# Attention scores: heads with 128 or 256 columns share one matmul, and the second layout keeps the keys in the array

## The edit

A unit now takes four heads where a head has 128 or 256 columns and two heads otherwise: 6 units a layout and group in place of 8. Heads share a matmul of up to 512 columns. In the second layout the keys of all four heads (`kt_`) are the weights, and the shifted queries, spread by four DMAs into a block diagonal `qp`, are moved; before, each head's `kp` was the weights and `qt2` was moved. `kp` has two buffers in place of four, `kt_` four in place of two, and the items' times are set anew.

```diff
+Q_UNITS = ((0, (0, 1, 2, 3)), (1, (0, 1, 2, 3)), (2, (0, 1)), (2, (2, 3)), (3, (0, 1)), (3, (2, 3)))
+K_UNITS = ((0, (0, 1)), (0, (2, 3)), (1, (0, 1)), (1, (2, 3)), (2, (0, 1, 2, 3)), (3, (0, 1, 2, 3)))
+LAST_OF = (1, 3, 4, 5)
...
-        for i in range(8):
-            yield 8 * g + i, ("q", g, i)
-            yield 8 * g + i + 12.3, ("k", g, i)
+        for i in range(6):
+            yield 8 * g + (0, 0.9, 2.4, 3.6, 4.9, 6.4)[i], ("q", g, i)
+            yield 8 * g + (0, 1.5, 3.0, 4.25, 5.5, 7.0)[i] + 12.6, ("k", g, i)
         for kt in range(NT):
             yield 8 * g + 2 * kt + 14.9, ("m", g, kt)
             yield 8 * g + 2 * kt + 16.9, ("pv", g, kt)
-        yield 8 * g - 11.2, ("K", g, 0)
+        yield 8 * g - 8.9, ("K", g, 0)
         yield 8 * g - 4.8, ("Q", g, 0)
         yield 8 * g + 9.6, ("Z", g, 0)
...
+def by_head(pair, heads, w):
+    if len(heads) == 2:
+        return pair[:, :, 0:w]
+    flat = pair.rearrange("p b k -> p (b k)")[:, 0:4 * w]
+    return flat.rearrange("p (h k) -> p h k", h=4)
...
                     sp.wait_ge(B_me, B_ROUNDS.passed("misc", it, item in EARLY, kind, g, 0))
+                    if kind == "K":
+                        sp.sem_inc(turns, 1)
+                        sp.wait_ge(B_s1, B_ROUNDS.passed("q", it, item in EARLY, "q", g - 2, 5))
                     for r in range(G):
                         rows = slice(SL * r, SL * r + SL)
-                        sp.dma_start(kp[rows, g % NG, r, :].bitcast(F32), kt_[rows, g % 2, :].bitcast(F32)
-                                     ).then_inc(B_kp[g % NG], 16)
+                        if kind == "K":
+                            sp.dma_start(kp[rows, g % 2, r, :].bitcast(F32), kt_[rows, g % NG, :].bitcast(F32)
+                                         ).then_inc(B_kp[g % 2], 16)
+                        else:
+                            sp.dma_start(qp[rows, g % 2, r, :].bitcast(F32), qt2[rows, g % 2, :].bitcast(F32)
+                                         ).then_inc(B_qp[g % 2], 16)
...
                 def scores_q(item):
                     _, g, i = item
-                    qt, hp = divmod(i, 2)
-                    ring = free_banks(item)
+                    qt, heads = Q_UNITS[i]
+                    pair = banks2[free_banks(item)]
...
-                    for h in range(2):
-                        dst = banks2[ring][:, h, 0:(qt + 1) * P]
-                        t_.matmul(dst, qt1[:, g % 2, qt * P:(qt + 1) * P], kp[:, g % NG, 2 * hp + h, 0:(qt + 1) * P],
+                    w = (qt + 1) * P
+                    each = min(len(heads), T // w)
+                    for n in range(len(heads) // each):
+                        h0 = heads[0] + n * each
+                        dst = pair[:, n, 0:each * w].rearrange("p (h k) -> p h k", h=each)
+                        t_.matmul(dst, qt1[:, g % 2, qt * P:(qt + 1) * P], kp[:, g % 2, h0:h0 + each, 0:w],
                                   start=True, stop=False)
-                        ins = t_.matmul(banks2[ring][:, h, qt * P:(qt + 1) * P], identb[:], mask_q[:],
+                        ins = t_.matmul(dst[:, :, qt * P:w], identb[:], mask_q[:].unsqueeze(1).broadcast_to([P, each, P]),
                                         start=False, stop=True)
                     ins.then_inc(B_s1, 1)
...
                 def scores_k(item):
                     _, g, i = item
-                    kt, hp = divmod(i, 2)
-                    ring = free_banks(item)
+                    kt, heads = K_UNITS[i]
+                    pair = banks2[free_banks(item)]
                     if i == 0:
-                        pe.wait_ge(B_me, B_ROUNDS.passed("misc", it, item in EARLY, "Z", g, 0))
-                    for h in range(2):
-                        dst = banks2[ring][:, h, 0:T - kt * P]
-                        ins = t_.matmul(dst, kp[:, g % NG, 2 * hp + h, kt * P:(kt + 1) * P], qt2[:, g % 2, kt * P:T],
+                        pe.wait_ge(B_qp[g % 2], 64 * B_ROUNDS.passed(f"Z{g % 2}", it, item in EARLY, "Z", g, 0))
+                    w = T - kt * P
+                    each = min(len(heads), T // w)
+                    for n in range(len(heads) // each):
+                        h0 = heads[0] + n * each
+                        ins = t_.matmul(pair[:, n, 0:each * w].rearrange("p (h q) -> p h q", h=each),
+                                        kt_[:, g % NG, kt * P:(kt + 1) * P], qp[:, g % 2, h0:h0 + each, kt * P:T],
                                         start=True, stop=True)
                     ins.then_inc(B_s2, 1)
```

More of the change, by code:

```diff
@@ L176 @@
     "m": lambda x: x[0] == "m", "pv": lambda x: x[0] == "pv", "ot": lambda x: x[0] == "pv" and x[2] == NT - 1,
-    "rows": lambda x: x[0] == "q" and x[2] == 7, "misc": lambda x: x[0] in "KQZOAW",
-    "K0": lambda x: x[0] == "K" and x[1] % NG == 0, "K1": lambda x: x[0] == "K" and x[1] % NG == 1,
-    "K2": lambda x: x[0] == "K" and x[1] % NG == 2, "K3": lambda x: x[0] == "K" and x[1] % NG == 3})
+    "rows": lambda x: x[0] == "q" and x[2] == 5, "misc": lambda x: x[0] in "KQZOAW",
+    "Z0": lambda x: x[0] == "Z" and x[1] % 2 == 0, "Z1": lambda x: x[0] == "Z" and x[1] % 2 == 1,
+    "K0": lambda x: x[0] == "K" and x[1] % 2 == 0, "K1": lambda x: x[0] == "K" and x[1] % 2 == 1})
 EARLY = B_ROUNDS.early
@@ L373, in build @@
         vp = Bm("vp", [P, 2, NT, H * SL])
-        kp = Bm("kp", [P, NG, G, T], F32R)
-        kt_ = Bm("kt", [P, 2, T], F32R)
+        kp = Bm("kp", [P, 2, G, T], F32R)
+        qp = Bm("qp", [P, 2, G, T], F32R)
+        kt_ = Bm("kt", [P, NG, T], F32R)
         qt1, qt2 = Bm("qt1", [P, 2, T], F32R), Bm("qt2", [P, 2, T], F32R)
@@ L385, in build @@
         B_mf, B_me = sem("B_misc_full"), sem("B_misc_empty")
-        B_kp = [sem(f"B_kp{i}") for i in range(NG)]
+        B_kp, B_qp = [sem(f"B_kp{i}") for i in range(2)], [sem(f"B_qp{i}") for i in range(2)]
         B_s1, B_mx, B_m = sem("B_scores_q"), sem("B_max"), sem("B_max_in_q")
@@ L537, in _, with spread_heads @@
             sp.wait_ge(B_const, 1)
-            def spread_keys(it, first, last=False):
-                skips = [Skip(B_ROUNDS, sp, B_kp[g], f"K{g}", 64) for g in range(NG)] if first else None
+            def spread_heads(it, first, last=False):
+                skips = {f"{kind}{par}": Skip(B_ROUNDS, sp, sems[par], f"{kind}{par}", 64) for kind, sems in
+                         (("K", B_kp), ("Z", B_qp)) for par in range(2)} if first else None
                 for item in B_ROUNDS.streams["misc"]:
@@ L542, in spread_keys @@
                     kind, g, _ = item
-                    if kind != "K" or (first and item not in EARLY) or (last and item in EARLY):
+                    if kind not in "KZ" or (first and item not in EARLY) or (last and item in EARLY):
                         continue
                     sp.wait_ge(B_me, B_ROUNDS.passed("misc", it, item in EARLY, kind, g, 0))
+                    if kind == "K":
+                        sp.sem_inc(turns, 1)
+                        sp.wait_ge(B_s1, B_ROUNDS.passed("q", it, item in EARLY, "q", g - 2, 5))
@@ L550, in spread_keys @@
                     if first:
-                        skips[g % NG].after(item)
-            spread_keys(-1, True)
+                        skips[f"{kind}{g % 2}"].after(item)
+            spread_heads(-1, True)
             with sp.Fori(0, B // 2 - 1) as it:
[L554 to L557, removed]
+                spread_heads(it, False)
+            spread_heads(B // 2 - 1, False, True)
@@ L558, in _ @@
+            for kind, sems in (("K", B_kp), ("Z", B_qp)):
+                for par in range(2):
+                    names = B_ROUNDS.streams[f"{kind}{par}"]
+                    sp.wait_ge(sems[par], 64 * (len(names) * (B // 2 + 2) - len(EARLY.intersection(names))))
             sp.sem_inc(B_end, 1)
@@ L657, in _ @@
             own.link(g.memset(vp[:].rearrange("p a t (h s) -> p (a t h) s", s=SL)[:, :, HD:HD + 1], 1.0))
+            g.memset(qp[:].bitcast(F32), 0.0)
             g.memset(kp[:].bitcast(F32), 0.0).then_inc(B_const, 1)
@@ L675, in masked @@
                     _, g_, kt = item
-                    pool.wait_ge(B_ex, B_ROUNDS.passed("k", it, item in EARLY, "k", g_, 2 * kt + 1))
+                    pool.wait_ge(B_ex, B_ROUNDS.passed("k", it, item in EARLY, "k", g_, LAST_OF[kt]))
                     pool.sem_inc(turns, 1)
@@ L992, in max_q @@
                     _, g, i = item
-                    qt, hp = divmod(i, 2)
+                    qt, heads = Q_UNITS[i]
                     dve.wait_ge(B_s1, B_ROUNDS.passed("q", it, item in EARLY, "q", g, i))
-                    v.tensor_reduce(mneg[:, g % 2, qt, 2 * hp:2 * hp + 2], banks2[pair_of_banks(item)][:, :, 0:(qt + 1) * P],
+                    v.tensor_reduce(mneg[:, g % 2, qt, heads[0]:heads[-1] + 1],
+                                    by_head(banks2[pair_of_banks(item)], heads, (qt + 1) * P),
                                     X, ALU.max, negate=True).then_inc(B_mx, 1)
@@ L1043, in dve_round @@
```

(27 more changed lines are left out.)

## The computation

```python
def _L0_attn_ref(x, Wk, Wq, Wv, Wo, bo, kln_w, kln_b, qln_w, qln_b):
    ...
    k = _layernorm(k, kln_w, kln_b)
    q = _layernorm(q, qln_w, qln_b)
    dot = jnp.einsum('bqhs,bkhs->bhqk', q, k) * scale
    causal = jnp.tril(jnp.ones((t, t), dtype=bool))
    dot = jnp.where(causal, dot, -jnp.inf)
    attn = jax.nn.softmax(dot, axis=-1)
    out = jnp.einsum('bhqk,bkhs->bqhs', attn, v).reshape(b, t, e)
    return out @ Wo + bo
```

## Baseline

| what | value |
|---|---|
| median of 3 runs | 1397.51 us (1395.35 to 1403.55) |
| the profiled execution | 1401.34 us, span 1399.5 us, mean granted clock 0.887 |
| 500 to 600 us: PE busy | 94.57 us |
| 500 to 600 us: DVE, ACT, GpSimd busy | 58.27, 55.85, 43.96 us |
| 500 to 600 us: granted clock | 0.98 |
| first and last start of the first layout's score matmuls (L1773) | 298.1 and 731.1 us |
| four transposes through bank 6 (L1833) | 0.60 us |
| the four heads' value matmuls (L1801), 512, 384, 256, 128 columns | 1.07, 0.85, 0.64, 0.43 us |
| two second-layout matmuls (L1787), 512 and 128 columns | 0.70 and 0.42 us |
| the projection W, four blocks (L1831) | 1.16 us |

### One profiled run, no edit

The page is one execution under the profiler, slowest core; times in us unless marked ns, Lnnn a source line. Parts: engine busy times, 40 slices in busy tenths (PEclk is TensorE's granted clock), DMA queues, the critical chain, the costliest instruction groups (busy, mean ns, idle before and its releaser), DMA issues.

```text
span 1399.5 us, 22113 instructions
## 1 busy us (share of the span) xinstructions
PE 1066.7 (76%) x6224; PEld 713.0 (51%) x6224; DVE 784.1 (56%) x1731; ACT 583.7 (42%) x1097; POOL 489.6 (35%) x586
## 2 busy tenths in 40 slices
PE   7699998859998998999996888777652114898860
PEld 4355544846565665665653544444441113786750
DVE  6677721336665665565664399999754243433245
ACT  6455544015554554655554645454520011232310
POOL 4100000563542534435211136355315362535350
PEclk9899999979999999999997999999875556988895
DMA  3012113500000000000003920000001001222106
GB/s 112 30 61 90 60 45 105 181 23 24 24 16 19 22 23 17 22 18 18 23 8 64 145 87 0 0 0 0 29 2 34 26 26 66 71 73 63 49 24 180
DMA packets 64145, 65.73 MB, mean 47 GB/s; under 512 B 7587, under 2 KB 53101, under 8 KB 62033
## 3 DMA queue, kind: packets, MB, share of 16 engines
q1 hardware_dynamic: 49488, 53.47, 14.6%
q0 software_dynamic: 4608, 6.61, 1.5%
q10 hardware_dynamic: 9984, 4.80, 1.3%
HBM read 29.90 MB, written 29.43 MB: 42 GB/s over the span
## 4 chain that ended last, share of the span: by engine, by line
PE 40%; DVE 17%; issue 12%; DVEq 3%; ACT 2%; DMA 2%; POOL 2%; POOLq 0%; ACTq 0%; SPq 0%
PE banks L1773 7%; PE banks L1787 6%; PE banks L1801 6%; PE banks L2027 5%; PE banks L2035 5%; PE banks L1833 3%; DVE B_mneg L995 3%; DVE D_gun L1156 2%; PE banks L1775 2%; DVE D_dmx L1112 2%; DVE D_sc L1143 1%; PE banks L1875 1%; DMA F_back<-y_dram 1%; PE banks L1981 1%; POOL rows_dram L820 1%
## 5 line engine op out<-in xcount | busy, mean ns | idle before, releaser
L995 DVE TENSOR_REDUCE B_mneg<-banks 128x2 f32<-128x256 f32 (+3 forms) x256 | 210.5, 825 | 169.2 <-PE banks L1775 160.4
L1462 ACT ACTIVATE B_pt<-banks 128x1024 f32<-128x1024 f32 (+3 forms) x256 | 180.4, 706 | 139.7 <-PE banks L1787 137.2
L679 POOL TENSOR_SCALAR_AFFINE_SELECT B_pt<-B_pt 128x512 f32<-128x512 f32 x128 | 81.5, 637 | 267.1 <-ACT B_pt L1462 265.6
L1773 PE MATMUL banks<-B_kp,B_qt 128*128 128x384 f32 (+3 forms) x512 | 172.5, 398 | 1.0 <-DVE B_mneg L995 0.4
L1787 PE MATMUL banks<-B_qt,B_kp 128*128 128x256 f32 (+3 forms) x512 | 143.6, 363 | 9.7 <-DVE B_mneg L995 6.3
L1773 PEld LDWEIGHTS banks<-B_kp,B_qt 128*128 128x128 f32 x512 | 101.7, 200 | 63.2 <-ACT B_pt L1462 37.9
L837 POOL DMA_INDIRECT y_dram<-F_yo,F_ide x80 | 79.9, 999 | 108.9 <-DVE F_yo L1310 85.5
L1775 PE MATMUL banks<-B_mask_q,B_identb 128*128 128x128 bf16 x512 | 117.1, 234 | 0.0
L1597 ACT ACTIVATE F_gh<-banks 128x512 f32<-128x512 f32 (+1 forms) x96 | 47.6, 528 | 140.2 <-PE banks L2027 110.9
L1801 PE MATMUL banks<-B_pt,B_vp 128*32 128x512 f32 (+3 forms) x1024 | 96.5, 449 | 6.5 <-issue 5.9
L820 POOL DMA_INDIRECT rows_dram<-F_xs,F_rowi x64 | 64.5, 1007 | 82.8 <-issue 59.5
(11 more groups left out here) (273 smaller groups left out, 2243.3 us busy)
## 6 DMA issues: line engine op xcount, KB each, us to landing
comb_dram<-C_comb SPq DMA_DIRECT2D x8, 1024.0 KB, 3.8
C_cst<-comb_dram SPq DMA_DIRECT2D x8, 1024.0 KB, 4.8
B_kp<-B_kt SPq DMA_DIRECT2D x128, 64.0 KB, 2.0
rows_dram<-D_zeros SPq DMA_DIRECT2D x8, 645.0 KB, 19.7
F_xe<-rows_dram SPq DMA_DIRECT2D x8, 645.0 KB, 4.0
C_w<-w_in SPq DMA_DIRECT2D x16, 256.0 KB, 2.9
y_dram<-D_zeros SPq DMA_DIRECT2D x2, 2048.0 KB, 20.4
F_gw<-mw_in SPq DMA_DIRECT2D x16, 256.0 KB
```

What stands on the lines that cost most here:

```text
L679: g.affine_select(out=w, in_=w, compare_op=ALU.is_ge, fill=0.0, base=0, pattern=[[0, G], [1, P]], channel_multiplier=-1).then_inc(B_md, 1)
L995: v.tensor_reduce(mneg[:, g % 2, qt, 2 * hp:2 * hp + 2], banks2[pair_of_banks(item)][:, :, 0:(qt + 1) * P], X, ALU.max, negate=True).then_ ...
L1462: a.activation(pt[:, 2 * hp:2 * hp + 2, PT_AT[kt]:PT_AT[kt] + w], banks2[pair_of_banks(item)][:, :, 0:w], ACT.Exp).then_inc(B_ex, 1)
L1773: t_.matmul(dst, qt1[:, g % 2, qt * P:(qt + 1) * P], kp[:, g % NG, 2 * hp + h, 0:(qt + 1) * P], start=True, stop=False)
```

## Expected

TensorE was taken to set the pace in the attention stage. Gains of 22 us (shared matmuls) and 10 us (fewer handoffs) less 21 us (waiting for the queries' DMAs) gave about 11 us less, 1386 us; range 1362 to 1413 us.

## Measured

Slower: a run takes 0.8% more time than it did.

The changed kernel takes 1410.35 us (median) against 1397.51 us; the ratio to the kernel before is 1.008, with a 95% interval of 1.0061 to 1.010. It is slower by 0.8%, where 1386 us was forecast. The profiled execution has a span of 1404.8 us (before: 1399.5).

The account below looks back on a forecast made before the run.

Parts of the forecast that it names:

- the charge for that wait: Second layout's first matmuls wait for the queries' four DMAs: stall of 0.7 to 1.3 us, charged 0.65 a group, 21 us.
- its way to the other side: Attention stage: full stall of 1.6 us, nothing given back, 51 us against 32, ending at 1417 us; slower had chance 0.28.
- The gain from sharing: TensorE's score matmuls, 11 in place of 16 a layout and group: saves about 0.7 us a group, 22 us.
- The gain from fewer units: Attention stage, 12 handoffs in place of 16 a group, fewer bank waits each: perhaps 0.3 us a group, 10 us.

## Afterwards

### Why the prediction was wrong

**The main cause.** The kernel became slower because the second layout's first matmuls wait, in every group of four heads, for four DMAs that spread the shifted queries: 32 waits, 46.4 us in the trace. The path that they end begins with the transposes of the shifted queries on TensorE (Z), goes on with ACT's copy, and then takes the four issues and the last landing. With Z two items earlier in TensorE's order, and nothing else changed, the waits fell to 5.5 us and the kernel took 1364.15 us, against 1410.35 for the change and 1398.67 for the kernel before beside it. With the path taken out altogether (the second layout then moves constant data) it took 1345.53 us.

**The step that failed: the charge for that wait.** The prediction saw the path and its length: 5.0 to 5.6 us from Z to the data, against 3.9 us of TensorE's work in between, or 4.3 with usual waits. Measured are 5.23 us for the first and 3.57 us for the second, read in the kernel without the path. (By the trace the units in that stretch have 256, 384, 128 and 384 columns a head; the prediction listed a 512-column unit among them, and put the projection W there in every fourth group, where it stands in one of eight.) It forecast a stall of 0.7 to 1.3 us and then charged only 0.65 us a group, 21 us in all, since DVE and ACT would catch up meanwhile and make other waits shorter. That did not happen. The median group is 1.67 us longer in the change than without the path (13.46 against 11.79), all of the difference between 5.23 and 3.57: about 53 us over 32 groups. There was hardly anything to give back: the first layout's weight loads wait as long for ACT in the change (25.5 us) as without the path (26.1 us). And the order on TensorE is fixed, so that it could do nothing else while it stood still.

**What the path's term should have been** follows from the prediction's own numbers: 5.0 to 5.6 less 3.9, times 32, is 35 to 54 us, which with its gains of 32 us makes 1400 to 1419 us. The prediction named this case, a full stall of 1.6 us with nothing given back, as its way to the other side, at 1417 us; the kernel ended at 1410. That the two are so near is in part luck: that case set 51 us against 32, and measured are 65 against 53.

**The gain from sharing was about right, in part by luck.** Forecast were 0.06 us a matmul in either layout, 0.7 us a group. With Z earlier, one matmul per head made the group 0.61 us longer (12.55 against 11.94) and the kernel 20 us slower (1383.9 against 1364.15), where 22 were forecast. But the saving was not equal in both layouts. By the starts of the matmuls, four heads of 256 columns in the second layout take 0.55 us either way, and four of 128 columns 0.47 against 0.31 us. In the first layout, where each head brings a mask matmul with weights of its own, four heads of 128 went from 0.72 to 0.37 us.

**The gain from fewer units was about right too, as far as is known.** Forecast were 0.3 us a group. Without the path the group takes 11.79 us against 12.69 before, 0.90 less; 0.61 of that is the sharing, and the remaining 0.3 is left for fewer units together with the new order and layout. This is a difference of runs; no run took the units back alone.

**What was not forecast at all** lies mostly at the ends of batches. Without the path the kernel is 53 us faster than before, and 32 times 0.90 us are only 29 of them. The two turns of the loop over batches in mid-stage cost 21.42 and 20.48 us a group before, and 14.94 us each without the path, 10 us beyond the 0.90; TensorE's pauses at these turns, shown at the end, are gone. The other batch ends are also cheaper by 1 to 2 us, and the drain behind the last group's key transposes by 6 us (52.1 against 46.1). In the two traces the stage, from the first key transposes to the last projection, is 46.4 us shorter (463.0 against 416.6); what is left of the 53 us lies outside of it, where nothing was changed, and stays open.

The sum thus runs: about 53 us gained by the change without its path, 65 us lost by the path, 12 us slower. Of the 65 us, 53 follow from 1.67 us in 32 groups, though they do not fall evenly: a group with the projection W in the stretch loses 0.66 us, and the four groups in which the clock fell lose 3.1 to 3.9 us each. The rest was not taken apart further.

### What to carry to other kernels

Where engines run a fixed order and one of them sets the pace, charge a new hop with its whole length less the work that stands in its shadow, once per round (here 5.23 less 3.57, and the group grew by 1.67 us). Do not discount it because other engines catch up, unless the trace shows waits that would become shorter. The hop through four DMAs here was as long as all but the last of the issues, plus the landing, plus the transposes and the copy ahead of them: 1.8, 2.0 and about 1.3 us. Put its start as early in the order as its inputs allow before judging the change that brought it: here moving one item by two places turned 0.8% slower into 2.5% faster.

### What was not expected of the hardware

TensorE pauses for 3 us where the loop over batches turns, but only in the kernel before and in those with one matmul per head, which have more instructions. In the kernel before (timeline, "issue" is a wait for nothing that the profile shows):

```profile
544.28 1.15 PE L1801 MATMUL banks<-B_pt,B_vp 128*32 128x512 f32 x8 [2.97 <-issue]
```

and in the changed kernel with one matmul per head:

```profile
560.89 0.77 PE L1821 MATMUL banks<-B_qp,B_kt 128*128 128x384 f32 x2 [3.08 <-issue]
```

Both have two such pauses (2.94 and 2.97; 3.07 and 3.08 us); with Z earlier and one matmul per head there is one, of 2.87 us, and with shared matmuls none. The queue that loads instructions goes the same way. The page's line of it (packets, MB, share of 16 engines) in the kernel before:

```profile
q8 instruction: 39, 0.64, 0.2%
```

and in the changed kernel:

```profile
q8 instruction: 19, 0.31, 0.1%
```

It has 39 packets in the kernels with two pauses, 30 in that with one, 19 in those with none. Between 420 and 640 us the kernel before has 18 of them, the changed kernel one. Each of the five pauses begins where a packet of 16 KB starts on this queue, at 427.4 and 541.3 us in the kernel before. That points to a loop whose code has to be loaded anew at each turn where there is more of it, and TensorE waiting for it; no run tested it, and the trace does not say whose code it was. The Trainium skill ("Advanced Engine Details and Errata", section "ISA Cache") puts the instruction cache of TensorE at 128 KB in lines of 16 KB; 0.64 MB in 39 packets are 16 KB each, which fits the lines, and no run here shows the size of the cache. So merging instructions may gain in a second way, at the turns of a loop.

Such a turn costs more than its pause. In the kernel before, the granted clock stood at half after the first of them (windows view: from and to in us, length, busy us and instructions of TensorE's matmuls, its weight loads, DVE, ACT and GpSimd, then granted clock, DMA share and GB/s):

```profile
429.10:435.90 6.80, 5.53 (x28) 3.57 (x32) 1.74 (x9) 1.19 (x2) 1.29 (x5) 0.50 0.01 2
```

0.50 is the lower level, 1.2 GHz. After the second it did so for 3.4 us.

The waits for the DMAs seem to cost clock in the same way. After a stall of 1.43 us before 565.21, the granted clock of the changed kernel fell to half for 3.4 us:

```profile
566.90:570.30 3.40, 3.40 (x19) 1.71 (x17) 1.75 (x2) 1.18 (x2) 0.57 (x1) 0.51 0.00 0
```

That happens four times between 312 and 700 us, near 338, 396, 567 and 680 us, each time within 2 us after a stall of 1.43 to 2.18 us; most stalls, of 1.4 to 1.5 us, are not followed by it. The four groups take 14.85 to 15.71 us against the median of 13.46. With Z earlier, and without the path, the clock stays at 1.00 from 312 to 699 us.
